# Feed-forward scale chains in one-column tensor-scalar form, and the next tile's first gated product moved in front of a tile's last maximum

**Profiler page.** One profiled execution on the slowest core, in us unless ns is written; L12 is line 12 of the kernel. 1 busy time (PEld: TensorE's weight loads), 2 busy tenths in 40 slices (PEclk: granted clock), 3 DMA queues, 4 the chain that ended last, 5 costly groups with the idle time before them and its releaser, 6 DMA issues. The chain is left out here.

```text
span 285.3 us, 5406 instructions; the slowest of 8 cores (280.9 to 285.3 us)
## 1 busy us (share of the span) xinstructions
PE 193.4 (68%) x2062; PEld 100.7 (35%) x2062; DVE 225.9 (79%) x365; ACT 183.9 (64%) x252; POOL 181.1 (63%) x327
## 2 busy tenths in 40 slices
PE   0296248454442789768985998649588786979872
PEld 0142126331341234543541654324244333434430
DVE  3699997999698227975989686999478898898883
ACT  2887584070983493988796869268366688487830
POOL 2588997487854008887685897778844756553610
PEclk9998557975755678895996899956979979899997
DMA  6982140000254605370002777100000000001001
GB/s 120 308 318 107 60 165 8 5 0 2 85 215 131 193 0 188 116 287 0 0 0 26 271 237 238 44 0 2 0 2 1 1 0 2 0 0 39 1 37 75
DMA packets 7514, 23.42 MB, mean 82 GB/s; under 512 B 1584, under 2 KB 1584, under 8 KB 6320
## 3 DMA queue, kind: packets, MB, share of 16 engines
q1 hardware_dynamic: 7488, 23.08, 24.5%
HBM read 19.67 MB, written 1.05 MB: 73 GB/s over the span
## 5 line engine op out<-in xcount | busy, mean ns | idle before, releaser
L1898 PE MATMUL ps<-w,wi_hi 128*128 128x512 f16 x128 | 30.8, 395 | 3.5 <-DVE f_vb L2020 1.8
L164 ACT ACTIVATE slot<-slot,w_inv 128x2048 f32<-128x2048 f32 x12 | 23.4, 1993 | 9.1 <-DVE w_inv L160 9.1
L1841 POOL TENSOR_TENSOR f_u3b<-f_vb,wi_hi 128x512 f32<-128x512 f32 x15 | 19.2, 1289 | 14.6 <-ACT f_q3b L1918 9.0
L506 PE MATMUL ps<-w 128*32 128x32 f32 x512 | 13.2, 227 | 19.3 <-DVE w L749 10.5
L1020 PE MATMUL ps<-wi_lo,xT_hi 128*128 128x512 f16 x48 | 21.7, 452 | 0.0
L1019 PE MATMUL ps<-wi_hi,xT_hi 128*128 128x512 f16 x48 | 21.5, 448 | 0.0
L506 PEld LDWEIGHTS ps<-w 128*32 128x32 f32 x512 | 12.3, 139 | 23.6 <-issue 14.5
L1898 PEld LDWEIGHTS ps<-w,wi_hi 128*128 128x128 f16 x128 | 12.5, 101 | 20.2 <-DVE f_vb L2020 2.8
L1351 DVE TENSOR_REDUCE mneg<-ps 128x4 f16<-128x1024 f32 x16 | 18.8, 1213 | 0.2 <-PE ps L1080 0.2
L1246 ACT ACTIVATE PT<-ps 128x1024 f32<-128x1024 f32 x16 | 15.5, 1020 | 5.0 <-PE ps L1144 5.0
L142 ACT ACTIVATE w<-slot 128x2048 f16<-128x2048 f32 x8 | 15.2, 1902 | 4.4 <-DMA slot<-L_ffn_w 4.4
(11 more groups left out here) (302 smaller groups left out, 649.6 us busy)
## 6 DMA issues: line engine op xcount, KB each, us to landing
slot<-L_ffn_w SPq DMA_DIRECT2D x12, 1024.0 KB, 7.1
slot<-L_attn_W_in SPq DMA_DIRECT2D x4, 768.0 KB, 11.0
f_re<-w SPq DMA_DIRECT2D x4, 288.0 KB, 2.7
f_im<-w SPq DMA_DIRECT2D x4, 288.0 KB, 3.1
slot<-L_attn_W_out SPq DMA_DIRECT2D x1, 1024.0 KB, 14.7
wi_hi<-L_ffn_g SPq DMA_DIRECT2D x1, 1024.0 KB, 7.2
out<-X SPq DMA_DIRECT2D x4, 256.0 KB, 2.0
small<-s4d_c SPq DMA_DIRECT2D x1, 512.0 KB, 5.7
```

The lines of the kernel that those rows point to most:

```text
L164: act.activation(self.piece(i), self.piece(i), ACT.Tanh, scale=self.inv[:, w:w + 1]).then_inc(self.squashed, 1)
L506: ins = pe.matmul(ps[QUADRANT * e:QUADRANT * (e + 1), bank, col + lo:col + NY * NB], r1[:, b, hh].rearrange("p u v -> p (u v)"), src[:, hh ...
L1841: pool.tensor_tensor(u3[:, cols], v[:, cols], g3[:, cols], ALU.mult).then_inc(K["f_u3"], 1)
L1898: ins = pe.matmul(ps[:, 2 * i + j % 2, :], qT[:, t, i, k, :], wT[:, k, 512 * j:512 * j + 512], start=(k == 0), stop=(k == KD - 1))
```

**Timings so far.**

| | us |
|---|---|
| median of 3 runs | 287.14 (286.03 to 287.24) |
| the profiled execution | 287.06 |
| its span, slowest core | 285.3 |
| VectorE busy | 225.9 (79%) |
| TensorE busy | 193.4 (68%) |
| feed-forward stage on the slowest core | from 217.7 to the end |
| VectorE, product of one chunk (L2020) | 0.68 to 0.69 each |
| VectorE, maximum of one chunk (L1984) | 0.67 to 0.69 each |
| VectorE, one-column tensor-scalar steps (L1583, L2065, L2076, L2078) | 0.14 to 0.22 each |
| VectorE, last maximum of tiles 0, 1 and 2 starts | 229.71, 244.86, 260.48 |
| GpSimd, two gain products of 512 columns (L1526) | 230.38 to 232.90, 245.54 to 248.03 |
| GpSimd, gain product of a chunk (L1841) | 237.53 to 238.80, 253.15 to 254.42 |
| VectorE waits for GpSimd in tile 3 | 0.46 |

**Reference program.**

```python
def _rmsnorm(x, g):
    return g * (x * jax.lax.rsqrt(jnp.mean(x * x, axis=-1, keepdims=True) + EPS))
def _act_quant(x):
    scale = 127.0 / jnp.clip(jnp.max(jnp.abs(x), axis=-1, keepdims=True), 0.0001, None)
    y = jnp.clip(jnp.round(x * scale), -128, 127) / scale
    return x + jax.lax.stop_gradient(y - x)
def _linear_bit(x, w, g):
    xq = _act_quant(_rmsnorm(x, g))
    wq = _ternary_quant(w)
    return jnp.einsum('bsd,od->bso', xq, wq)
swish = jax.nn.silu(_linear_bit(x, w1, g1))      # (b, 256, 2048)
x_v = _linear_bit(x, w2, g2)
h = swish * x_v
return _linear_bit(h, w3, g3)
```

**Patch.** In `front.scales` each of two tensor-scalar operations over two columns becomes two of one column. In the chain of `s3`, two products of one column and a maximum become two tensor-scalar operations (eight steps instead of nine). And `value(0)` of the next tile goes from that tile's beginning to the place before `largest(T, 3)`; the counts of the semaphores follow.

```diff
--- before.py
+++ after.py
@@ -1478,7 +1478,7 @@
 
 
 
-    SC = 3
+    SC = 5
 
     def u_of(self, T):
         return self.odd_u if T % 2 else self.u
@@ -1588,11 +1588,13 @@
         dve.wait_ge(self.K["f_am"], T + 1)
         dve.wait_ge(self.K["f_pow"], T + 1)
         rms, topr = self.rms[T % 2][:], self.topr[T % 2]
-        dve.tensor_scalar(self.top[:, t, :], self.amax[T % 2], rms, 1e-4, ALU.mult, ALU.max).then_inc(sc, 1)
-        dve.wait_ge(sc, n + 1)
+        for i in range(2):
+            dve.tensor_scalar(self.top[:, t, i:i + 1], self.amax[T % 2][:, i:i + 1], rms, 1e-4, ALU.mult, ALU.max).then_inc(sc, 1)
+        dve.wait_ge(sc, n + 2)
         dve.reciprocal(topr, self.top[:, t, :]).then_inc(sc, 1)
-        dve.wait_ge(sc, n + 2)
-        dve.tensor_scalar(self.s12[T % 2], topr, rms, 127.0, ALU.mult, ALU.mult).then_inc(sc, 1)
+        dve.wait_ge(sc, n + 3)
+        for i in range(2):
+            dve.tensor_scalar(self.s12[T % 2][:, i:i + 1], topr[:, i:i + 1], rms, 127.0, ALU.mult, ALU.mult).then_inc(sc, 1)
 
     def factor(self, dve, t):
 
@@ -1763,7 +1765,7 @@
 
     CHUNKS = HID // 512
 
-    S3, ST = 9, 5
+    S3, ST = 8, 5
     LAST = TT * B - 1
 
     with ExitStack() as ctx:
@@ -1912,7 +1914,7 @@
             @block.scalar
             def _(act):
                 def quantise_hidden(T):
-                    act.wait_ge(K["f_s3"], S3 * T + 9)
+                    act.wait_ge(K["f_s3"], S3 * (T + 1))
 
                     n = HID // 2 if T == LAST else HID
                     act.activation(q3[:, 0:n], u3[:, 0:n], ACT.Identity, scale=s3[:], bias=off[:, 0:1]).then_inc(K["f_q3"], 1)
@@ -2014,7 +2016,7 @@
                 def tile(c, t, back, two_on, ahead):
                     T = 2 * c + t
 
-                    def value(j):
+                    def value(j, T=T):
                         dve.wait_ge(K["f_silu"], CHUNKS * T + j + 1)
                         dve.wait_ge(K["f_b"], CHUNKS * T + j + 1)
                         tt(v[:, 512 * j:512 * j + 512], ps[:, 2 + j % 2, :], gate[:, j % 2, :], ALU.mult).then_inc(K["f_v"], 1)
@@ -2022,8 +2024,7 @@
                         for i, last in enumerate(last_residuals):
                             norm.residual(dve, B - 1, i, *last)
                         norm.statistics(dve, B - 1)
-                    value(0)
-                    if T == 0:
+                        value(0)
                         norm.normalise(dve, B - 1)
                     if back == 2:
                         residual(c - 1, t, T - 2)
@@ -2064,18 +2065,20 @@
                     d2 = d12[:, t, 1:2]
                     step(2, ts(x[1], x[0], d2, 1.0 / HID, ALU.mult, ALU.mult))
                     step(3, ts(x[2], x[1], d2, RMS_EPS, ALU.mult, ALU.add), False)
+                    if ahead:
+
+                        value(0, T + 1)
                     largest(T, 3)
                     if not ahead:
                         q3_out(T - 1)
                     dve.wait_ge(K["f_am3"], CHUNKS * T + 4)
                     step(4, dve.tensor_reduce(x[3], am3[:], AX.X, ALU.max), False)
                     dve.wait_ge(K["f_pow3"], T + 1)
-                    step(5, tt(x[4], rms3[:], d2, ALU.mult))
-                    step(6, tt(x[5], x[4], x[3], ALU.mult))
+                    step(5, ts(x[4], rms3[:], d2, None, ALU.mult))
                     top = top3[:, t:t + 1]
-                    step(7, ts(top, x[5], 1e-4, None, ALU.max))
-                    step(8, dve.reciprocal(x[7], top))
-                    step(9, ts(s3[:], x[7], x[4], 127.0, ALU.mult, ALU.mult), False)
+                    step(6, ts(top, x[3], x[4], 1e-4, ALU.mult, ALU.max))
+                    step(7, dve.reciprocal(x[7], top))
+                    step(8, ts(s3[:], x[7], x[4], 127.0, ALU.mult, ALU.mult), False)
                 run(tile)(dve)
 
                 dve.wait_ge(K["f_s3"], S3 * (LAST + 1))
```

**Effect.** New time over old: 1.0094, so slower.

| | before | after |
|---|---|---|
| median us | 286.21 (285.75 to 287.24, 6 runs) | 289.69 (288.35 to 290.21, 6 runs) |
| ratio | 1 | 1.0094, 95% interval 1.0064 to 1.0124 |
| span of the profiled execution, slowest core | 285.3 | 287.9 |
| feed-forward stage, most cores | 67.6 | 70.0 |
| feed-forward stage, cores with a lowered TensorE clock at tile 1's last product | 69.1 (one core) | 71.6 (three cores) |

The ratio is not the quotient of the two medians; that would be 1.0122, which lies in the interval too.

The account below looks back on a forecast made before the run. One chain through VectorE's s3, quantising, GpSimd, input scales and TensorE was taken to bound each feed-forward tile. Delays less scale savings gave +3.8 us, or +3.2 after about 0.5 of slack: 290.3 us, range 287.8 to 292.2.

Parts of the forecast that it names:

- The main cause: At tile ends, the moved product waits for the next tile's first silu; the last maximum and all of s3 wait behind it.
- the one-column forms save about 0.8 us at each of two input scale chains: Input scale chains on the path: one-column steps in place of the two-column f_top of 1.15 us take off 0.8 us each.
- quantising of tile 0 starts 1.0 us later: First tile border: quantising starts at about 234.6 us instead of 233.60, 1.0 us later, saved products already counted.
- At the border of tiles 1 and 2: Quantising of tile 1 starts at about 250.6 us instead of 248.72, 1.9 us later; input scales take off 0.8.
- At the border of tiles 2 and 3: Quantising of tile 2 starts at about 264.8 us instead of 262.28, 2.5 us later; input scales take off 0.8.
- the last tile swallows 0.5 us: Last tile: about 0.5 us of slack where VectorE waits for GpSimd, taken off the added time.
- The forecast's sum: Feed-forward stage: +1.0 -0.8 +1.9 -0.8 +2.5 = +3.8 us, and +3.2 us after the last tile's slack.
- The strongest way to the other side: Early next silu, product fills VectorE's idle time; only savings show, about 3 us, 284.2 us; faster by over 0.5% given 0.12.

**Why the prediction was right, and where its steps missed.**

Forecast were 290.3 us, in a range of 287.8 to 292.2, and the median was 289.69 (ratio 1.0094, interval 1.0064 to 1.0124). The main cause is the one that was named. The next tile's first gated product, put in front of a tile's last maximum, has to wait for the next tile's first silu, and VectorE runs its program in order, so the last maximum and the whole of `s3`, the scale of the finished tile, wait with it. After the change VectorE waited 2.42, 1.86 and 3.46 us there, and ScalarE started quantising 3.0 to 3.3 us after that silu. With the product at its old place and the one-column forms kept, the kernel took 283.96 us, 5.7 us less than with the move, and quantising started 0.57 us behind the start of the silu at the first border. With the move alone, in the old forms, it took 293.32 us. With the product put back at the border of tiles 2 and 3 alone, it took 287.23 us, and the way from the quantising of tile 1 to that of tile 2 fell from 15.3 to 12.8 us at the full TensorE clock.

The change is thus a gain of some 3.5 us and a loss of some 6 us in one. In the feed-forward stage, on cores whose TensorE was not slowed at tile 1's last product, the two show more clearly: 67.6 us before, 63.1 with the forms alone, 70.0 with both. With the forms alone TensorE's clock stayed up at the last products of tiles 0 and 1 on all eight cores, and the 4.5 us gained rest on that: with the `s3` form alone, a core slowed there lost 1.4 to 1.6 us.

Step by step:

- That the one-column forms save about 0.8 us at each of two input scale chains was right. With the new form in the `s3` chain only, the kernel took 285.64 us, and the two stretches with such a chain were 0.7 and 0.8 us longer than with both forms.
- That quantising of tile 0 starts 1.0 us later was right: from the start of the stage it took 16.9 us in place of 15.9.
- At the border of tiles 1 and 2 the forecast was 1.9 us later, less 0.8 for the scales, and this step failed: quantising of tile 1 followed that of tile 0 after 14.8 us on the slowest core, 0.3 less than before. The forecast took the start of the next silu, 247.56 us, from the profiled core, where TensorE had run part of tile 0's last product at 1.2 GHz (mean granted clock 0.70), from 241.35 to 246.66 us. After the change the clock stayed at 2.4 GHz there and that product took from 240.21 to 243.82, 1.7 us less. Seven of the eight cores had that slow stretch. The eighth already showed what it was worth: its silu came at 241.10, 12.3 us behind the quantising of tile 0 (228.83) instead of 14.0, and its `s3` was no earlier for it. So before, this slow stretch lay hidden behind `s3`, and it was no part of the chain to be added up. Worked out from the eighth core, the sum comes out: 12.3 to the silu, less 0.8 for the scales, and 3.3 from the silu to quantising make 14.8.
- At the border of tiles 2 and 3 it was 2.5 us less 0.8, and that held on five cores: 15.3 us in place of 13.6. On three cores it was 17.0, as TensorE ran part of tile 1's last product at 1.2 GHz there, where nothing hides it. One of those cores was the slowest of the profiled execution. The forecast had no term for this.
- That the last tile swallows 0.5 us failed. The two stretches after tile 2's quantising took 22.9 us and 23.0 before. VectorE's wait for GpSimd was there as before, 0.47 us: GpSimd's product waits for ScalarE's late quantising and moved along with it, so the wait was no slack.
- The forecast's sum was +3.2 us for the stage (its own terms, 3.8 less 0.5, make 3.3). The stage grew by 2.4 us on five cores and by 4.0 on three. The second border was put 1.4 us too high, the last tile 0.4 too low, and the slow clock on three cores, worth 1.6, was lacking. That these cancel to within 1 us is luck, and so is the closeness of 290.3 to 289.69; the direction and most of the size are not.
- The strongest way to the other side was a next silu so early that the product fills idle time of VectorE. The first half came true at the second border, where the clock rose, and even there the product waited 1.86 us.

The Trainium skill, TensorE: Matmul & The Clock Gate, section What's actually happening, says that the clock's state goes by how busy the engine has lately been. The traces bear that out only in part. After an idle gap of 2.35 us in front of tile 0's last product seven of eight cores fell before the change; with the one-column form in the `s3` chain alone, the same gap was followed by a fall on two of eight. After gaps of 2.15 us in front of tile 1's product three of eight cores fell after the change. After the gap of 1.6 us that both forms together leave in front of tile 0's product no core fell, in this or any other kernel here. So the forms may be what lifted the clock at tile 0's product, by shortening the gap; that this is the cause was not tested, and what decides between cores with the same gap is open.

**What to carry to other kernels.**

An instruction that is moved forward in an engine's program brings its wait with it, for everything behind it. Before moving one, read when its operands are ready (here the end of the next tile's silu) against when the instructions it overtakes would have run: where those are on the chain and could have started first, it belongs behind them, even if its own result is wanted early. And test the parts of a change one by one; here a form that gains 1.3% was hidden in a kernel that lost 0.9%.

Small steps between engines are worth a look at their length beside an idle and beside a busy GpSimd. A step of 1.2 us that should be 0.2 can be cured by its form: one column, and scalars in place of a second tensor.

**What the runs showed of the hardware that was not expected.**

- A one-column reciprocal and one-column tensor-scalar steps with a scalar read from SBUF keep their 0.16 to 0.21 us beside GpSimd's gain products of 512 columns (with the forms alone, from 231.35 to 232.24 us, beside products from 231.23 to 233.75), where a one-column product of two tensors took 1.19 and a two-column tensor-scalar 1.15. A two-column reciprocal beside such a product was not held up either (0.17 us, at 237.60 after the change). The Trainium skill, VectorE: DVE Perf Modes, section Mode 2×_2P, states that a tensor-scalar operation from SBUF to SBUF can be split over both read ports when its outermost dimension longer than one is even, or odd and equal on both sides; that the two-column step is held up and the one-column step is not fits it.
- TensorE's clock fell to 1.2 GHz for part of a tile's last product in a way that changed from kernel to kernel. In the profiled execution before, each core had one such fall, seven at tile 0's product and one at tile 1's; after the change three cores had one, at tile 1's; with the move alone all eight at tile 1's and five at tile 0's as well; with the product put back at the last border alone three, at tile 1's; with the `s3` form alone two at tile 0's and three at tile 1's; with both forms and no move none. Each fall cost 1.4 to 1.7 us where the product was on the chain, and nothing where `s3` was later anyway.
